# Cross-attention and expert FFN on eight cores: one exponential per pair of heads, interleaved score matmuls, and x's statistics computed once

**Trace summary.** How to read it: one execution, slowest core, us unless ns; L and a number is a source line. 1 busy time by engine, 2 the same in 40 slices (tenths; PEclk the granted TensorE clock), 3 DMA queues, 4 the chain that set the end, 5 groups by cost and what they waited for, 6 DMA issues and landing times.

```text
span 72.1 us, 813 instructions; the slowest of 8 cores (68.5 to 72.1 us)
## 1 busy us (share of the span) xinstructions
PE 58.6 (81%) x276; PEld 40.1 (56%) x276; DVE 33.2 (46%) x97; ACT 21.8 (30%) x46; POOL 10.4 (14%) x23
## 2 busy tenths in 40 slices
PE   3980073797797989898888997999999999999950
PEld 3970042686563736373636332955544578888820
DVE  4040989997745252605500205561786785050020
ACT  0703500506552617170708302000403322522200
POOL 5030431889900000000000000003000000000000
PEclk9999655555555555555555555555599999999999
DMA  0798999999999300000000000000000000000002
GB/s 5 180 256 299 392 312 302 315 331 332 379 342 310 136 0 0 0 0 0 5 0 0 0 0 0 0 9 0 0 0 0 0 0 0 0 0 0 0 0 73
DMA packets 2307, 7.17 MB, mean 99 GB/s; under 512 B 384, under 2 KB 1280, under 8 KB 2176
## 3 DMA queue, kind: packets, MB, share of 16 engines
q1 hardware_dynamic: 2016, 6.61, 28.4%
q10 hardware_dynamic: 288, 0.52, 2.8%
HBM read 7.00 MB, written 0.13 MB: 99 GB/s over the span
## 4 chain that ended last, share of the span: by engine, by line
PE 75%; DMA 7%; DVE 6%; ACT 6%; issue 1%; SPq 1%
PE S L678 16%; PE ST L597 13%; PE AV L614 8%; PE MR L703 8%; DMA cst<-consts_dram 7%; PE MR L583 5%; PE S L576 4%; ACT qm L320 4%; PE MR L586 4%; PE ST L678 4%; PE S L646 3%; PE MR L614 3%; DVE S L410 2%; PE AV L623 2%; PE ST L693 2%
## 5 line engine op out<-in xcount | busy, mean ns | idle before, releaser
L597 PE MATMUL ST<-qm,ks 32*128 32x256 f32 x32 | 11.0, 478 | 3.7 <-ACT qm L320 3.7
L410 DVE TENSOR_REDUCE S<-S 128x4 f32<-128x1024 f32 x8 | 9.8, 1228 | 6.2 <-PE S L576 6.2
L678 PE MATMUL S<-wgu,cT 128*128 128x256 f32 (+3 forms) x32 | 11.9, 530 | 0.0
L597 PEld LDWEIGHTS ST<-qm,ks 32*128 32x128 f32 x32 | 8.0, 310 | 5.4 <-ACT qm L320 5.2
L576 PE MATMUL S<-ks,qs 32*128 32x256 f32 x32 | 7.4, 466 | 4.1 <-DVE qs L399 4.1
L324 ACT ACTIVATE probs<-ST 128x512 f32<-128x512 f32 (+1 forms) x17 | 9.6, 569 | 2.8 <-PE ST L597 2.5
L678 PEld LDWEIGHTS S<-wgu,cT 128*128 128x128 f32 x32 | 7.0, 229 | 3.8 <-issue 3.4
L320 ACT ACTIVATE qm<-MR 64x256 fp32r<-64x256 f32 x8 | 3.0, 378 | 16.5 <-PE MR L586 16.5
L576 PEld LDWEIGHTS S<-ks,qs 32*128 32x128 f32 x32 | 5.4, 312 | 4.4 <-issue 4.4
L703 PE MATMUL MR<-wd,hT 128*128 128x256 f32 (+1 forms) x28 | 6.7, 379 | 0.0
L614 PE MATMUL AV<-probs,vt 128*32 128x256 f32 x48 | 6.5, 634 | 0.0
(11 more groups left out here) (91 smaller groups left out, 63.9 us busy)
## 6 DMA issues: line engine op xcount, KB each, us to landing
wd<-wd_dram SPq DMA_DIRECT2D x1, 1792.0 KB, 18.1
wgu<-wgu_dram SPq DMA_DIRECT2D x2, 512.0 KB, 12.6
wgu<-wgu_dram SPq DMA_DIRECT2D x1, 960.0 KB, 9.9
wgu<-wgu_dram SPq DMA_DIRECT2D x1, 832.0 KB, 11.1
wgu<-wgu_dram SPq DMA_DIRECT2D x1, 712.0 KB, 7.1
ys<-ys_dram ACTq DMA_DIRECT2D x1, 384.0 KB, 5.7
xs<-xs_dram SPq DMA_DIRECT2D x1, 384.0 KB, 6.2
ys<-ys_dram ACTq DMA_DIRECT2D x1, 128.0 KB, 3.2
```

The costliest lines, as they stand in the source:

```text
L410: dve.tensor_reduce(maxima_of(p), S[p % 2][:, :, :].rearrange("p h (c s) -> p (h c) s", s=L), AX.X, ALU.max, negate=True).then_inc(s_max, 1)
L597: mm = pe.matmul(ST[h % 2][:, c, :], ks[r, g, 128 * c:128 * c + 128], qm[r, g, :], start=True, stop=True)
L678: mm = pe.matmul((up_bank if up else gate_bank)(j)[:, 0:width], cT[:, c, :], w[:, c, :], start=(c == 0), stop=(c == TC - 1))
```

**Old kernel.**

| what | value |
|---|---|
| device time, median of 3 runs (lowest to highest) | 74.81 us (74.06 to 74.96) |
| span of the profiled execution, slowest core | 72.1 us |
| spans of the eight cores in it | 68.5 to 72.1 us |
| TensorE matmuls, busy | 58.6 us (81%) |
| TensorE weight loads, busy (they overlap the matmuls) | 40.1 us (56%) |
| VectorE busy | 33.2 us (46%) |
| ScalarE busy | 21.8 us (30%) |
| GpSimd busy | 10.4 us (14%) |
| mean granted TensorE clock, slowest core | 0.692 of full speed |

**Computes.**

```python
def _L0_xattn_ref(qkv, y):                      # qkv, y: (8, 128, 256)
    q = qkv.reshape(bs * 16, 8, 256)            # 16 heads of 8 channels
    k = v = y.reshape(bs * 16, 8, 256)
    scale = 1.0 / math.sqrt(math.sqrt(8))
    weight = jnp.einsum('bct,bcs->bts', q * scale, k * scale)
    weight = jax.nn.softmax(weight, axis=-1)
    a = jnp.einsum('bts,bcs->bct', weight, v)
    return a.reshape(bs, -1, length)
...
x = x + jnp.tanh(g_xattn[0]) * _L0_xattn_ref(_layernorm(x, axis=-1), ctx_2048)
x = x + jnp.tanh(g_ffn[0]) * _L0_ffn_ref(_layernorm(x, axis=-1), ...)
```

**Modification.**

- The queries of group 0 and the sign columns come in x0, those of the keys in y0; x itself (xtok) is the second load and the constants are the third.
- The layernorm statistics of group 0 are still taken from its rows. Those of groups 1 to 3 are taken once, from xtok with its 128 channels on the partitions; GpSimd spreads them over four column pairs (wmr), one matmul with a selection matrix brings them to the rows of heads, and ScalarE copies them out. GpSimd then makes the queries of groups 1 to 3, which VectorE made before.
- qn of group 0 is ScalarE's instead of VectorE's.
- ST0 and ST1 become one tile ST2 that holds a pair, and one exponential of 128x1024 serves it.
- The maxima go to nmx in SBUF instead of back into S. GpSimd splits them for pairs 4 to 7; the scores of pair p + 2 wait for the reduction of pair p, not for its split.
- TensorE's order: the shift of pair p + 1 comes before the shifted scores of pair p, and these alternate with the scores of pair p + 3. The filler matmuls become 22 in front, 5 after the first scores and 5 after the statistics matmul.

The core of the diff:

```diff
-C_ID, C_SGQ, C_SGK, C_L4, C_L8 = 0, 128, 129, 130, 146
-C_ALL = 210
+C_ID, C_SEL, C_L4, C_L8, C_OWN = 0, 128, 256, 272, 336
+C_ALL = 340
+POOL_FROM = 4
+FILL_START, FILL_MAX, FILL_STAT = 22, 5, 5
...
-        ST = [ps(f"ST{n}", [128, TC, L]) for n in range(2)]
+        ST2 = ps("ST2", [128, 2, TC * L])
...
-            sp.dma_start(xs[:, 0, :], xs_dram[:, 0, :]).then_inc(x0_in, 16)
+            sp.dma_start(x0[:, :], x0_dram).then_inc(x0_in, 16)
+            sp.dma_start(xtok[:, :], x).then_inc(x_in, 16)
             sp.dma_start(cst[:, :], consts).then_inc(const_in, 16)
-            sp.dma_start(xs[:, 1:GROUPS, :], xs_dram[:, 1:GROUPS, :]).then_inc(x123_in, 16)
+            sp.dma_start(xs[:, :, :], xs_dram).then_inc(xs_in, 16)
             sp.dma_start(gates[:, :], gates_in_dram.partition_broadcast(128)).then_inc(gates_in, 16)
             sp.dma_start(vtok[:, :, :], yT).then_inc(v_in, 16)
             sp.dma_start(xTsb[:, :, :], xT).then_inc(xT_in, 16)
-            sp.dma_start(xtok[:, :], x).then_inc(x_in, 16)
...
+            pool.wait_ge(w_ve, 1)
+            pool.tensor_tensor(wmv[:, 1:2], wve[:, :], mhalf[:, :], ALU.pow).then_inc(w_rstd, 1)
+            pool.wait_ge(const_in, 16)
+            pool.wait_ge(w_rstd, 1)
+            pool.tensor_tensor(wmr[:, :, :], wmv[:, :].unsqueeze(1).to_broadcast([W, GROUPS, 2]),
+                               cst[:, C_OWN:C_OWN + GROUPS].unsqueeze(2).to_broadcast([W, GROUPS, 2]),
+                               ALU.mult).then_inc(w_spread, 1)
...
+                pool.wait_ge(xs_in, 16)
+                pool.wait_ge(rows_done, 1)
+                pool.tensor_scalar(q[:, g, :], xs[:, g - 1, :], rows_mr[:, g, 0:1], rows_mr[:, g, 1:2],
+                                   ALU.subtract, ALU.mult).then_inc(q_done, 1)
...
+            def parts_of_maxima(p):
+                m = nmx[:, p, :].rearrange("p (h c) -> p h c", c=TC)
+                pool.wait_ge(s_max, p + 1)
+                pool.wait_ge(m_t, p - 1)
+                pool.tensor_scalar(maxima_column(p, M_HI), m, 1.0, 1.0, ALU.mult, ALU.mult).then_inc(m_hi, 1)
+                pool.wait_ge(m_hi, p + 1)
+                pool.tensor_tensor(maxima_column(p, M_LO), m, maxima_column(p, M_HI).bitcast(F32),
+                                   ALU.subtract).then_inc(m_lo, 1)
+
+            for p in range(POOL_FROM, PAIRS):
+                parts_of_maxima(p)
...
+            act.wait_ge(y0_in, 16)
+            act.activation(kn[:, 0, :], y0[:, 0:L], ACT.Copy, scale=sgk).then_inc(kn_done, 1)
+            act.wait_ge(q0_done, 1)
+            act.activation(qn[:, 0, :], q[:, 0, :], ACT.Copy, scale=sgq).then_inc(qn0_done, 1)
+            act.wait_ge(ys_in, 16)
+            act.activation(kn[:, 1:GROUPS, :], ys[:, :, :], ACT.Copy, scale=sgk).then_inc(kn_done, 1)
             act.wait_ge(const_in, 16)
-            act.wait_ge(y0_in, 16)
-            act.activation(kn[:, 0, :], ys[:, 0, :], ACT.Copy, scale=sgk).then_inc(kn_done, 1)
             act.activation(identr[:, :], ident, ACT.Copy).then_inc(identr_set, 1)
-            act.wait_ge(y123_in, 16)
-            act.activation(kn[:, 1:GROUPS, :], ys[:, 1:GROUPS, :], ACT.Copy, scale=sgk).then_inc(kn_done, 1)
...
+            act.wait_ge(rows_mm, 1)
+            act.activation(rows_mr[:, :, :].rearrange("p g n -> p (g n)"), row_statistics, ACT.Copy).then_inc(rows_done, 1)
...
-            def exponentials(h, c=slice(0, TC)):
-                act.wait_ge(st_mm, h + 1)
-                act.activation(probs[:, h, c, :], ST[h % 2][:, c, :], ACT.Exp).then_inc(exp_done, 1)
+            def exponentials(p):
+                act.wait_ge(st_mm, p + 1)
+                act.activation(probs[:, 2 * p:2 * p + 2, :, :].rearrange("p h c t -> p (h c t)"), whole(ST2),
+                               ACT.Exp).then_inc(exp_done, 1)
+
+            def half_exponentials(p, c):
+                act.wait_ge(st_mm, p + 1)
+                act.activation(probs[:, 2 * p:2 * p + 2, c, :], ST2[:, :, L * c:L * c + L], ACT.Exp).then_inc(exp_done, 1)
 
             shifted_queries(0)
-            for p in range(PAIRS):
-                exponentials(2 * p)
-                if p + 1 < PAIRS:
-                    shifted_queries(p + 1)
-                    exponentials(2 * p + 1)
-                else:
-                    for c in range(TC):
-                        exponentials(2 * p + 1, slice(c, c + 1))
-                if p == 0:
-                    act.wait_ge(xmean_mm, 1)
-                    act.activation(xmean[:, :], input_means, ACT.Copy).then_inc(xmean_sb, 1)
+            exponentials(0)
+            shifted_queries(1)
+            act.wait_ge(xmean_mm, 1)
+            act.activation(xmean[:, :], input_means, ACT.Copy).then_inc(xmean_sb, 1)
+            for p in range(1, PAIRS - 1):
+                shifted_queries(p + 1)
+                exponentials(p)
                 if p == 3:
                     attention_copy(0)
+            for c in range(TC):
+                half_exponentials(PAIRS - 1, c)
...
+            dve.wait_ge(x_in, 16)
+            dve.bn_stats(wst[:, :], xtok[:, :]).then_inc(w_bn, 1)
...
+            dve.wait_ge(w_bn, 1)
+            dve.bn_aggr(wmv[:, :], wst[:, :]).then_inc(w_mv, 1)
+            dve.wait_ge(w_mv, 1)
+            dve.tensor_scalar(wve[:, :], wmv[:, 1:2], EPS, float(CH), ALU.add, ALU.mult).then_inc(w_ve, 1)
...
-                dve.tensor_reduce(maxima_of(p), S[p % 2][:, :, :].rearrange("p h (c s) -> p (h c) s", s=L),
+                dve.tensor_reduce(nmx[:, p, :], S[p % 2][:, :, :].rearrange("p h (c s) -> p (h c) s", s=L),
                                   AX.X, ALU.max, negate=True).then_inc(s_max, 1)
+                if p >= POOL_FROM:
+                    return
...
-            maxima(0)
-            queries(1, 1)
-            statistics(2)
-            statistics(3)
-            variances(2, 4)
-            maxima(1)
-            queries(2, 2)
-            queries(3, 2)
-            for p in range(2, PAIRS - 1):
+            dve.wait_ge(mxs_set, 1)
+            for p in range(PAIRS):
...
-            busy(20)
-            pe.wait_ge(const_in, 16)
...
+            def scores_may_start(p):
+                if p >= 2:
+                    pe.wait_ge(s_max, p - 1)
+                if p % 2 == 0:
+                    pe.wait_ge(qs_ready[p // 2], 1)
+                    pe.wait_ge(ks_ready[p // 2], 1)
+
+            def shifted_scores_may_start(p):
+                pe.wait_ge(m_done, p + 1)
+                if p:
+                    pe.wait_ge(exp_done, p)
...
+            def shifted_scores(p):
+                shifted_scores_may_start(p)
+                for c in range(TC):
+                    for n in range(2):
+                        mm = score_less_maximum(p, c, n)
+                mm.then_inc(st_mm, 1)
+
+            def both_scores(p, ahead):
+
+                shifted_scores_may_start(p)
+                scores_may_start(ahead)
+                for c in range(TC):
+                    for n in range(2):
+                        st = score_less_maximum(p, c, n)
+                        s = score(ahead, c, n)
+                st.then_inc(st_mm, 1)
+                s.then_inc(s_mm, 1)
...
+            def spread_statistics():
+
+                pe.wait_ge(const_in, 16)
+                pe.wait_ge(w_spread, 1)
+                pe.matmul(row_statistics, cst[:, C_SEL:C_SEL + 128], wmr[:, :, :].rearrange("p g n -> p (g n)"),
+                          start=True, stop=True).then_inc(rows_mm, 1)
+
             def input_mean():
-                pe.wait_ge(dve_set, 2)
+                pe.wait_ge(mean_set, 1)
                 pe.wait_ge(xT_in, 16)
+                pe.wait_ge(rows_done, 1)
                 for c in range(TC):
                     mm = pe.matmul(input_means, mean_of[:, :], xTsb[:, c, :], start=(c == 0), stop=(c == TC - 1))
                 mm.then_inc(xmean_mm, 1)
 
+            pe.wait_ge(idle_set, 1)
+            busy(FILL_START)
             scores(0)
             scores(1)
+            busy(FILL_MAX)
+            spread_statistics()
+            busy(FILL_STAT)
             pe.wait_ge(identr_set, 1)
             shift(0)
-            for p in range(PAIRS):
-                scores_less_maxima(2 * p)
-                if p + 2 < PAIRS:
-                    scores(p + 2)
-                scores_less_maxima(2 * p + 1)
-                if p == 0:
-                    input_mean()
+            scores(2)
+            shifted_scores(0)
+            scores(3)
+            shift(1)
+            input_mean()
+            for p in range(1, PAIRS):
+                if p + 1 < PAIRS:
+                    shift(p + 1)
+                if p + 3 < PAIRS:
+                    both_scores(p, p + 3)
+                else:
+                    shifted_scores(p)
                 if p >= 2:
                     values((p - 2) // TC, p % TC)
-                if p + 1 < PAIRS:
-                    shift(p + 1)
```

(138 more changed lines are left out.)

22 lines of the change are left out of this document (5 added, 17 removed).

**Effect.** The changed kernel took 66.03 us (median of 5 runs, 65.62 to 66.64), and the kernel before, beside it, 74.24 us (74.05 to 74.96). The ratio is 0.887 (95% interval 0.872 to 0.901), so the gain is 8.2 us, nearly twice the 4.3 us that were forecast. The span of the slowest core fell from 72.1 to 63.5 us.

What follows compares the result with a forecast made beforehand. The prediction took TensorE's program order as the bound. Shift 2.9, scores 1.0 and head 0.7 us sum to 4.6 us, less 0.3 us for the clock: 70.5 us, between 66.5 and 73.4 us.

Steps and rivals of the forecast that it cites:

- 2.9 us for the shift: Attention loop: moving each shift one pair ahead hides ScalarE's qm copy, removing 0.41 us in each of seven pairs.
- 1.0 us for the scores: Attention loop: a pair's score part gets shorter by 0.1 to 0.2 us, 1 us in all.
- The interleaving itself: Loop's scores: alternating matmuls of different row groups may shorten them by 0.1 to 0.2 us a pair.
- The head: Before the loop: first scores start about 1.5 us earlier, some 0.8 us is spent again, 0.7 us left.
- group 1's queries: Head: waiting for GpSimd's qs, with ten filler matmuls and the statistics matmul, spends some 0.8 us again.
- Exponential and maxima: Loop: values and shift (1.86 us) cover the wait of about 1.1 us for ST2; maxima on GpSimd cost nothing.
- The clock: Granted clock: 0.3 us taken off for a rise that need not move; an earlier rise would give several us more.

**Why the gain was twice the forecast.**

The main cause of the 8.2 us is that the loop over pairs lost its waits: the period of a pair fell from 3.7 to 2.57 us. Three things had held it, and the change removed all three: the copy of the shifted queries, an exponential that was held back behind that copy, and row groups that shifted and plain scores shared. The prediction counted the first only, so its 2.9 us for the shift was near, and its 1.0 us for the scores was less than a third of what was gained there.

- **The copy of the shifted queries.** The prediction said that TensorE waits 0.41 us in each of seven pairs for ScalarE's copy qm, and that moving the shift one pair ahead would save 2.9 us. That mechanism was right, the count was not. With the shift alone put back behind the values, the new kernel took 69.5 us, 3.5 us more. In the trace the full wait (0.39 us for the copy and 0.06 us around it) comes back ahead of five pairs only; ahead of pairs 1 and 2, the new kernel waits for GpSimd's queries and for an exponential instead. What makes the sum larger all the same is 0.07 us a pair that scores lose when they start behind an idle TensorE, and above all one whole shift (0.83 us) that the new order places in time in which TensorE waits anyway. That the size came near is in part luck.
- **The held exponential and the shared row groups.** The term for the scores is the step of the prediction that failed. The prediction took the 1.41 us from a pair's first shifted score to its values as matmul work, and gave the interleaving 0.1 to 0.2 us of it a pair, 1 us in all. In fact 0.6 us of it was waiting: once both limits were gone, a pair's scores took 0.82 us with the old order of matmuls and shift. ScalarE did a pair's second exponential behind the next pair's copy, although its input was ready some 2 us earlier, and the second head's shifted scores waited for that exponential to free their bank. At the same time the plain scores of pair p + 2 lay on the two row groups of the shifted ones, so that each row group had four matmuls one behind the other. Either alone is enough to keep a pair's scores at 1.2 to 1.4 us. With only the exponentials moved ahead of the copy, the kernel before took 72.1 us against 74.1 us. Its last two pairs, which have no plain scores beside them, fell to 0.80 us, but pairs 2 to 5 still took 1.2 to 1.3 us for their scores and had a period of 3.54 or 3.64 us. With only the plain scores taken from pair p + 3, under the new head, it took 73.0 us and the periods were 3.6 to 3.7 us (the head is the work before the loop). With both, and the shift still last, it took 69.8 us and the period was 3.13 us. So the two together are worth 3.2 us. That kernel also has one exponential for a pair where the old one had two, but this is not what helped: with two, moved ahead of the copy, the pairs without plain scores beside them had the same period (3.11 us). The plain scores of pair p + 3 were not tried in the kernel before with nothing else changed.
- **The interleaving itself**, which the prediction named as the reason for shorter scores, brings nothing measurable. With the matmuls of the new kernel put back by head it took 66.3 us, and with shifted and plain scores one after the other 66.0 us, against 66.0 us for the new kernel. What matters is which row groups the eight matmuls lie on, not their order.
- **The head.** The prediction gave it 0.7 us. The kernel that keeps only the new head, the split of the maxima on GpSimd and the plain scores of pair p + 3 gained 1.05 us (73.01 against 74.06 us). The size is about right, by a different path. The first scores began at 7.55 us instead of 9.30 us on the slowest cores, 1.75 us earlier where 1.5 us were forecast, and the shifted scores of pair 1 began 0.8 us earlier (16.31 against 17.10 us). What took the rest was not group 1's queries, as the prediction had it, but those of group 2: GpSimd's first query operation, which the prediction did not price, takes 1.22 us for each group, and the chain runs through it twice.
- **Exponential and maxima.** The prediction said that values and shift (1.86 us) would cover the one exponential of 128x1024. It takes 1.02 us, and for pairs 3 to 6 this held. Ahead of pair 2 there are no values, only a shift of 0.83 us, and TensorE waits 0.33 us for the exponential; ahead of the last pair there is no shift, only 1.01 us of values (the pair before it ended its scores at 29.37 us, the last one's began at 30.56 us), which costs about 0.2 us. That GpSimd's split of the maxima costs nothing agrees with the chain, in which no such operation stands. Whether GpSimd's split costs or gains anything was not tried alone.
- **The clock.** The prediction took 0.3 us off for a rise that need not move, and named an earlier rise as the way to several us more. On the slowest cores the granted clock was 0.5 through the whole loop in both kernels. There the rise came some 9 us earlier (near 43 us instead of near 52 us), but at the same place in the work, inside the first FFN block. That block took 5.85 us on six cores and 7.7 to 8.1 us on two in both kernels. So neither the loss of 0.3 us nor the several us came: from the end of the loop on, the slowest core was 0.3 us faster.

The steps by device time are 1.05 us for the head, 3.2 us for the two waits in the scores, 0.3 us for the matmul order (within the spread) and 3.5 us for the shift, 8.0 us of the 8.2 us. The kernels were not all timed side by side, and the kernel before took 74.06, 74.24 or 74.67 us beside them, so each step is known to some tenths. By the gains over the kernel before that stood beside each (1.05 and 4.83 us), the second step is 3.8 us. The shift's step does not hang on this: between kernels timed side by side it is 3.6 us, from 69.8 to 66.3 us with the matmuls by head, and from 69.5 to 66.0 us without.

The Trainium skill says, on the page "TensorE: Matmul & The Clock Gate", section "Architectural detail: the array is 16× 32×32, not 1× 128×128", that ScalarE works as a strict first-in, first-out queue. The trace agrees: it idled 1.79 and 1.87 us with a ready exponential behind a copy that was not.

**What to carry to other kernels.**

A stretch of busy or overlapping matmuls in a chain can hide a wait. Price it by the shortest the same matmuls take elsewhere, and look at the other engine's timeline for an idle time with ready work queued behind it. Where two limits lie on one stretch, removing one of them shows little there (at most 0.2 us of 0.6 us a pair in this kernel), so try both together before either is called harmless. Put on an in-order engine first what is ready first, and let matmuls that may overlap use row groups that the work beside them leaves free.

**What the hardware showed that was not expected.**

- By the recorded starts, TensorE lets matmuls on other row groups pass one that has to wait for its own. In the kernel with the score matmuls put back by head, the program has two shifted matmuls on one row group, four plain ones, then two shifted ones on another. By the row groups, the seventh of the eight began 0.02 us after the first, and the second, on the first one's row group, about 0.35 us after it. The trace does not number the matmuls, but in any reading two plain ones began ahead of the second shifted one. The Trainium skill says, on the same page under "The mechanism", that matmuls start and end in program order, with none passing another. The starts recorded here do not agree, and neither does the length: eight matmuls on four row groups took 0.74 to 0.81 us in this order, as when they alternate. The Trainium skill also gives, on that page under "Measured speedup vs the span model", about 4 ns of issue for each further matmul that is packed beside others, and this agrees: in the new kernel four matmuls on different row groups began within 0.01 us. Ends are modelled in these traces, so they say nothing on the order of ends.
- On GpSimd a subtraction and multiplication of 128x256 with two columns as scalars took 1.22 us in each of three groups, while a multiplication with one column and a constant took 0.48 us. On VectorE, in the kernel before, the former took 0.40 to 0.41 us in three groups and 0.65 us in the fourth. The cause was not tried.
- The recorded granted clock can mislead. Core 7 of the kernel before is listed at 1.000 of full speed throughout, yet its matmuls in the loop took as long as on core 0, which is listed at 0.5 (values 1.01 us, shift 0.51 and 0.33 us on both).
